# The joint of two attentions: another order of projections, transposes and bias additions

**Profile.** One profiled execution on the slowest core, in us unless ns is written; L12 is line 12 of the kernel. 1 busy time (PEld: TensorE's weight loads), 2 busy tenths in 40 slices (PEclk: granted clock), 3 DMA queues, 4 the chain that ended last, 5 costly groups with the idle time before them and its releaser, 6 DMA issues.

```text
span 2734.4 us, 41371 instructions
## 1 busy us (share of the span) xinstructions
PE 2677.7 (98%) x14090; PEld 2299.1 (84%) x14090; DVE 1765.1 (65%) x2672; ACT 1752.7 (64%) x2619; POOL 652.3 (24%) x399
## 2 busy tenths in 40 slices
PE   9999999999999999979999999999999999997999
PEld 6888888888888888867888888888888888876777
DVE  4455555555555555567777777777777777775665
ACT  2766666666666666648777778777778787762332
POOL 5233333333333333332011111110111111102331
PEclk9999999999999999989999999999999999999999
DMA  4111111111111111100000000000000000003221
GB/s 169 59 57 49 55 48 55 58 45 53 58 58 58 58 58 58 44 12 32 32 31 31 31 31 31 31 8 22 31 31 31 31 31 31 23 0 108 92 92 46
DMA packets 40068, 128.45 MB, mean 47 GB/s; under 512 B 5280, under 2 KB 5408, under 8 KB 39648
## 3 DMA queue, kind: packets, MB, share of 16 engines
q1 hardware_dynamic: 40032, 128.00, 13.6%
HBM read 125.88 MB, written 2.10 MB: 47 GB/s over the span
## 4 chain that ended last, share of the span: by engine, by line
PE 48%; DVE 5%; issue 1%; ACT 1%; DVEq 0%; ACTq 0%
PE pS L87 5%; PE pS L89 5%; PE pS L88 5%; PE pQK L87 5%; PE pQK L89 5%; PE pQK L88 5%; PE pS L1388 4%; PE pG L87 2%; PE pG L88 2%; PE pG L89 2%; PE pV L89 2%; PE pV L88 2%; PE pV L87 2%; PE pQK L1424 1%; DVE sq_lo L1285 1%
## 5 line engine op out<-in xcount | busy, mean ns | idle before, releaser
L87 PE MATMUL pQK<-xT_hi,w_hi 128*128 128x512 f32 x1024 | 407.6, 398 | 2.3 <-ACT rst L1185 2.3
L89 PE MATMUL pQK<-xT_hi,w_lo 128*128 128x512 f32 x1024 | 399.9, 391 | 0.0
L88 PE MATMUL pQK<-xT_lo,w_hi 128*128 128x512 f32 x1024 | 399.6, 390 | 0.0
L87 PE MATMUL pV<-wv_hi,xT_hi 128*128 128x256 f32 x1024 | 292.5, 286 | 0.0
L88 PE MATMUL pV<-wv_lo,xT_hi 128*128 128x256 f32 x1024 | 289.6, 283 | 0.0
L89 PE MATMUL pV<-wv_hi,xT_lo 128*128 128x256 f32 x1024 | 289.6, 283 | 0.0
L597 POOL TENSOR_TENSOR sq_acc<-sq_acc,sq 128x512 f32<-128x512 f32 x64 | 82.7, 1293 | 781.3 <-ACT sq L657 781.3
L1118 POOL TENSOR_TENSOR w_lo<-raw,w_hi 128x512 fp32r<-128x512 f32 x64 | 82.7, 1313 | 747.8 <-ACT w_hi L1150 747.8
L89 PEld LDWEIGHTS pQK<-xT_hi,w_lo 128*128 128x128 f32 x1024 | 192.8, 188 | 41.2
L87 PEld LDWEIGHTS pQK<-xT_hi,w_hi 128*128 128x128 f32 x1024 | 193.2, 189 | 39.6 <-issue 2.7
L735 DVE TENSOR_TENSOR pr<-pS,decay 128x512 f32<-128x512 f32 (+1 forms) x128 | 73.9, 620 | 236.0 <-PE pS L89 226.9
(11 more groups left out here) (234 smaller groups left out, 7237.6 us busy)
## 6 DMA issues: line engine op xcount, KB each, us to landing
raw<-in_w SPq DMA_DIRECT2D x32, 768.0 KB, 4.3
raw_v<-in_v SPq DMA_DIRECT2D x32, 512.0 KB, 6.1
raw_o<-in_o SPq DMA_DIRECT2D x32, 512.0 KB, 3.5
raw<-in_w SPq DMA_DIRECT2D x32, 512.0 KB, 6.1
sw<-in_sum_w SPq DMA_DIRECT2D x32, 336.0 KB, 2.9
sm<-in_sum_m SPq DMA_DIRECT2D x32, 336.0 KB, 3.3
acc<-in_fw SPq DMA_DIRECT2D x14, 512.0 KB, 3.6
acc<-in_fm SPq DMA_DIRECT2D x14, 512.0 KB, 4.4
```

Source lines behind the costliest of these rows:

```text
L87: nc.tensor.matmul(dst, a_hi, b_hi, start=first, stop=False)
L88: nc.tensor.matmul(dst, a_hi, b_lo, start=False, stop=False)
L89: return nc.tensor.matmul(dst, a_lo, b_hi, start=False, stop=last)
```

**Timings so far.**

| what | value |
| --- | --- |
| median of three runs | 2735.74 us |
| profiled execution, own time | 2736.22 us |
| its span in the profile | 2734.4 us |
| TensorE busy | 2677.7 us (98%) |
| VectorE busy | 1765.1 us (65%) |
| ScalarE busy | 1752.7 us (64%) |
| GpSimd busy | 652.3 us (24%) |
| mean granted TensorE clock | 0.993 of full speed |

**Computes.**

```python
xn = _layernorm(x)
x = x + linear_attention(xn) + lora_ffn(xn)     # 32 heads of 128: silu(q, k, v), decay, RMS norm, sigmoid gate, out_w
xn = _layernorm(x)
x = x + softmax_attention(xn) + swiglu_ffn(xn)  # 32 heads of 128: bias, RMS norm of q and k, softmax, Wo + bo; weights base + mean|d| * sign(d)
return x
```

**Modification.** The edit reorders the calls of the joint in all four engine programs; nothing is computed otherwise. On TensorE the values of `LAST` are projected ahead of its scores, and the norms of the first softmax unit come between the third and the fourth output tile of the second batch. On GpSimd the last two additions of squares and the last weight difference come ahead of the split of the value weights, and the bias additions of the second half wait for the last `xT_lo`. ScalarE and VectorE follow with another order.

```diff
 # gpsimd, in pair()
-            difference(2 * t + 1)
             if not last:
+                difference(2 * t + 1)
 # tensor: output() takes a list of tiles
-        def output(t, b):
+        def output(t, b, tiles=range(ST)):
...
 # block.gpsimd
                 after.split_low(0, 0)
+                attn.square(UNITS - 1, 1)
+                attn.square(UNITS, 1)
+                attn.difference(HEADS - 1)
                 after.split_values_low(0)
-                attn.square(UNITS - 1, 1)
                 between.output_bias(pool, 0)
-                attn.square(UNITS, 1)
                 after.split_low(1, 1)
+                pool.wait_ge(norm.xlo_done, TT)
                 between.output_bias(pool, 1)
 # block.scalar
                 after.split_values_high(0)
+                attn.high_v(LAST, 2)
                 attn.earlier(LAST, 3)
+                attn.high_qk(LAST)
+                attn.sigmoid(LAST, 3)
                 norm.deviations(act, 0)
-                attn.high_qk(LAST)
-                attn.high_v(LAST, 2)
-                attn.sigmoid(LAST, 3)
                 attn.gated(LAST, 3)
...
                 between.root(act, 1)
+                after.inverse_norms(0)
                 act.wait_ge(lin.pv_done, UNITS)
                 after.values_high(0, 0)
-                after.inverse_norms(0)
                 norm.deviations(act, 1)
 # block.vector
+                after.constants()
                 attn.run()
-                after.constants()
                 between.mean_squares(dve, 0)
                 attn.add_out(PAIRS, 0, (0, 1))
                 between.inverse_root(dve, 0)
+                attn.add_out(PAIRS, 0, (2,))
                 between.produce(dve, 0, lin.out_added)
-                attn.add_out(PAIRS, 0, (2,))
-                between.produce(dve, 1, lin.out_added)
                 attn.add_out(PAIRS, 0, (3,))
-                between.produce(dve, 2, lin.out_added)
-                between.statistics(dve, 0)
-                between.produce(dve, 3, lin.out_added)
-                between.statistics(dve, 1)
+                for j in range(1, ST):
+                    between.produce(dve, j, lin.out_added)
+                    between.statistics(dve, j - 1)
+                between.statistics(dve, ST - 1)
+                attn.low_v(LAST, 2)
                 attn.decayed(LAST, 3)
-                between.statistics(dve, 2)
-                between.statistics(dve, 3)
+                norm.variances(dve, 0)
                 attn.decayed_low(LAST)
-                norm.variances(dve, 0)
-                attn.low_v(LAST, 2)
                 attn.low_qk(LAST)
+                attn.gated(LAST, PAIRS - 1, 3)
                 norm.scales(dve, 0)
...
                 for j in range(ST):
                     norm.normalise(dve, j)
-                attn.gated(LAST, PAIRS - 1, 3)
                 attn.gated_low(LAST, 3)
...
-                attn.add_out(PAIRS, 1, (0, 1, 2))
+                attn.add_out(PAIRS, 1, (0, 1))
                 after.squares_low(0)
-                attn.add_out(PAIRS, 1, (3,))
+                attn.add_out(PAIRS, 1, (2, 3))
...
                 after.values_low(0, 0)
+                after.scaled(0)
                 norm.scales(dve, 1)
                 for j in range(ST, TT):
                     norm.normalise(dve, j)
-                after.scaled(0)
                 after.biased(1, 1, 0)
+                after.scaled_low(0)
                 after.biased(1, 1, 1)
-                after.scaled_low(0)
 # block.tensor
                 attn.output(PAIRS, 0)
+                attn.project_v(LAST, 1, 1)
                 pe.wait_ge(lin.out_added, 8 * (PAIRS - 1) + 3)
                 attn.scores(LAST)
-                attn.project_v(LAST, 1, 1)
...
-                attn.output(PAIRS, 1)
+                attn.output(PAIRS, 1, (0, 1, 2))
+                after.norms(0)
+                attn.output(PAIRS, 1, (3,))
+                between.weight_sums(pe)
                 pe.wait_ge(lin.sq_added, UNITS)
-                between.weight_sums(pe)
                 between.square_sums(1)
                 pe.wait_ge(soft.wv_lo_done, 1)
                 after.project_v(0, 0, 0)
-                after.norms(0)
                 after.project_qk(1, 0, 1, 0)
```

More of the change, by code:

```diff
@@ L628, in gpsimd @@
         h = Helpers()
-        h.run, h.square = run, square
+        h.run, h.square, h.difference = run, square, difference
         return h
@@ L856, in values @@
             ins.then_inc(pv_done, 1)
-        def output(t, b):
+        def output(t, b, tiles=range(ST)):
             pe.wait_ge(g_lo_done, 4 * t - 2 + 2 * b)
             pe.wait_ge(o_lo_done, t)
-            for j in range(ST):
+            for j in tiles:
                 ts = slice(j * P, (j + 1) * P)
```

**Forecast.** The prediction took TensorE's four waits in the 85 us joint as the bound: 5.5 us gained through the second, about 8 with the fourth, 10 with the third, less 1.5, net 8.5 us: 2727 us, range 2721 to 2733.5.

**Effect.** New time over old: 0.9957, so close to no change.

The kernel takes 2724.02 us (median of 6 runs, 2722.57 to 2726.17) against 2735.64 us before (6 runs on the same chip, 2734.97 to 2736.59): 11.6 us less, ratio 0.9957, 95% interval 0.9946 to 0.9967.

The account below looks back on a forecast made before the run.

Parts of the forecast that it names:

- First wait: Joint, 5.5 us wait for the last values' low part: last but one weighting of values starts 4 us earlier.
- running total: Sum of the gains forecast in the joint through the second wait: 5.5 us.
- Second wait: Joint, 4.9 us wait: bias additions moved behind VectorE's three `pr_lo`, worth 2.9 us, about 1.4 us given back.
- Fourth wait: Joint, 2.3 us wait for the logarithm: earlier norms save it and some half clock, less about 1.5 us.
- Third wait: Joint, 4.0 us wait: normalising the second half loses its bias additions too, worth some 2 us.
- Given back: First softmax: the second half's bias additions, about 6 us of GpSimd, now run beside it; 1.5 us charged.

**Why the prediction was right in direction and low in size.**

The main cause is GpSimd's order in the joint of the two attentions. GpSimd's element-wise work, above all the additions of the output bias to the residual (first half behind the first batch's layer norm, second half behind the second's) and a split of weights, ran beside VectorE operations that have all their operands in SBUF, and these took two to over three times as long: the three operations that make `pr_lo` (the low part of the decayed scores) 4.48 us instead of 1.60, the second half's normalising 3.86 instead of 1.92, the first sum into the residual 2.57 instead of 0.75. All three stand in the chain that TensorE waits for. With GpSimd's program of the change put alone into the kernel before, it took 2726.06 us against 2736.00, 9.9 us less; the whole change takes 11.6 us off. With everything but GpSimd's program it took 2730.23 us against 2736.05, 5.8 us less. The two halves overlap (9.9 + 5.8 is more than 11.6): either one alone hides a part of what the other hides, and what the rest adds to GpSimd's order, 1.7 us, is within the noise. That it is mainly the additions and not the order as such is shown by the whole change with the old GpSimd order and without the bias additions: 2722.88 us.

The prediction said 2727 us, 8.5 us faster; measured were 11.6. It named the additions beside `pr_lo` and beside the second half's normalising, but gave them 4.9 us before what is given back, where GpSimd's order alone was worth 9.9; the split beside the first sum into the residual it did not have. Before, TensorE waited four times in the joint in the prediction's count (three more waits, of 0.6 to 1.9 us, were not among the four), in this order: 5.5 us for `v_lo` (the low part of the last values) ahead of the weighting of unit `LAST`'s values, 4.9 us for `pr_lo` ahead of that of unit `UNITS` (these are the last two units of the first attention), 2.3 us for `rst` (the logarithm in the norms) ahead of the second softmax unit's projections, and 4.0 us for `xT_lo` (the low part of the second half's transposed layer norm) ahead of the first softmax scores; the prediction calls the last of these the third and the one for `rst` the fourth. Step by step, by TensorE's starts in one profiled run of each kernel, counted from the first square sums of the joint:

- **First wait, 4 us from projecting the last values ahead of the last scores.** The weighting of values started 5.2 us earlier (21.2 to 16.0), and what it now waits for is the scores' chain, as forecast. The mechanism was told in part: with GpSimd's order alone it starts 1.8 us earlier, since GpSimd's split of the value weights no longer stretches the first sum into the residual. With only the projection order and the steps on these values undone, the wait grew from 1.9 to 4.2 us.
- **What was missed there: the clock.** Behind that wait TensorE ran the weighting and the next scores in 6.3 us before (starts at 1192.04 and 1198.31), partly at half clock (granted 0.58), and in 3.9 us after (1185.68 and 1189.54), all at full clock. That is 2.4 us that the sum did not have, and in these two traces the largest part of its being too low: the running total at the second wait was to be 5.5 us and is 8.7 (34.32 to 25.66). 1.6 of the 2.4 us are in the weighting, whose result VectorE's next steps wait for. It is in part luck: with the norms put back behind the outputs the same stretch took 5.4 us (granted 0.68), and that kernel's median was no higher.
- **Second wait, 2.9 us from `pr_lo` without the bias additions, 1.4 of it given back.** `pr_lo` fell from 4.48 to 1.61 us, as said. From the first transposes to the weighting of unit `UNITS` the gain is 1.0 us (6.9 to 5.8), not 1.5: VectorE now starts on these scores 2.6 us behind TensorE instead of 0.8, since the first half's normalising comes late, as forecast, and is stretched to 2.87 us by an addition of squares, which the prediction did not have.
- **Fourth wait, about 2.5 us net from norms ahead of the last output tile. This step failed.** From the weighting of unit `UNITS` to the second softmax unit's projections the gain is 1.3 us (23.0 to 21.7), of which 1.1 is clock in the first unit's projections. The wait for the logarithm (2.3 us) went, but a wait of 1.84 us for `sq_lo` took its place, because VectorE waited 1.5 us for GpSimd's late weight difference and the first half's bias additions stretched `sq_lo` from 1.22 to 2.21 us. The difference was charged; the additions beside `sq_lo` were not in the sum. With the difference put back early the wait was 0.90 us, and with the old GpSimd order and no additions 0.56. With the norms put back behind the outputs, the kernel took 2723.73 us: this part of the change is worth nothing that can be measured.
- **Third wait, some 2 us.** From the second unit's projections to the first softmax scores the stretch went from 15.9 to 13.2 us, 2.6 us less. The term was sized too small, and a part of what it was worth was lost again. The additions stretched not only the normalising but also the scaling of queries and keys behind it (3.47 us, 1.41 without them), 4.0 us together, and with GpSimd's order alone in the kernel before the stretch fell by just that, to 11.8 us. VectorE's and ScalarE's chain sets this start: from the reciprocal ahead of the normalising to the scores it took 12.1 us before, 7.7 after and 8.1 with GpSimd's order alone. In the whole change TensorE starts the second unit's projections earlier against that chain (the reciprocal comes 5.5 us behind that start, 3.8 before), so less of it shows.
- **Given back, 1.5 us.** From the first softmax scores to the transposes of the probabilities 1.4 us more (8.3 to 9.6). Only a third is the bias additions (`sq_lo` 1.68 instead of 1.22 us); the rest is the clock, as the scores ran at half clock throughout. The right size is partly luck: with the additions there the stretch took 9.0 us where the scores ran at full clock (three other kernels), and without them 8.3, as before.

The Trainium skill says in SBUF — State Buffer, section Who interferes with whom, that a VectorE instruction with two SBUF inputs "contends with a GpSimd instruction that reads SBUF" and that the order of issue decides which of the two is held up. The trace agrees on the first: beside the bias additions `sq_lo`, with two inputs in SBUF, took 2.21 us against 1.22, and the sums with one input in `pS`, which is not in SBUF, kept 0.67 to 0.69 us. No run here tests the order of issue.

Not settled: how much of the 2 to 4 us of the projection order is its own. With it undone the medians differ by 4.0 us (with overlapping intervals) and the joints of the profiled runs by 1.9.

**What to carry to other kernels.**

Where an engine waits for a chain through VectorE, look at what GpSimd does at that moment before reordering anything: a VectorE group that takes two or three times its usual time with no wait in front of it may have such a neighbour (here each of them had), and moving the GpSimd work behind the chain can be worth more than the new order of the chain. Follow it through every group that the GpSimd work runs beside, not only the first. Expect the moved work to stretch what stands at its new place, and look for each such place. And ask what the clock costs behind a wait: 2.4 us came back in one profiled run where the first wait was 3.6 us shorter, but here the clock counted only where TensorE's own work was in the chain that ends the next wait.

**What the runs showed of the hardware.**

Beside GpSimd's element-wise work, VectorE work was stretched whether it read two tensors from SBUF (`pr_lo`, 1.60 to 4.48 us) or one tensor and scalars (normalising, 1.92 to 3.86; the copy that makes `ones_r`, 0.22 to 2.41). Work that read its tensor from PSUM was not: with GpSimd's old order the additions into `qk` kept 0.74 us inside 5.98 us of bias additions. Nor were the layer norm's statistics, which read one tensor from SBUF: with the norms put back behind the outputs they kept 0.68 us inside a split of 3.41 us.

The clock behind a wait was not the same each time. At the same place, behind a wait of 1.88 us, the kernel after went on at full clock (weighting and scores in 3.9 us), and with the norms put back, behind 1.89 us, it fell to half for most of the same work (5.4 us, 1186.59 to 1192.01). Behind a wait of 2.46 us there it was full without the bias additions (3.9 us) and mostly half with them, both in GpSimd's old order (5.4 us). Behind the wait of 2.34 us for the logarithm the projections took 7.1 us before and 5.6 us with the norms put back. The two levels are 1.2 GHz (0.50) and 2.4 GHz (1.00). So a single profile can be some 2 us off at each such place: undoing the projection order cost 5.1 us at the first transposes and only 1.9 at the end of the joint, and medians of several runs with their intervals are what can be compared.
